# Second stage of a vision tower in pairs of tiles: fp32r passes of 256 tokens, and heads added by accumulating DMAs

**Trace summary.** How to read it: one execution, slowest core, us unless ns; L and a number is a source line. 1 busy time by engine, 2 the same in 40 slices (tenths; PEclk the granted TensorE clock), 3 DMA queues, 4 the chain that set the end, 5 groups by cost and what they waited for, 6 DMA issues and landing times.

```text
span 698.9 us, 17463 instructions
## 1 busy us (share of the span) xinstructions
PE 666.7 (95%) x6552; PEld 599.6 (86%) x6552; DVE 612.9 (88%) x1217; ACT 441.0 (63%) x880; POOL 252.3 (36%) x391
## 2 busy tenths in 40 slices
PE   5699999999999998899999999999999999999986
PEld 4678888888888877799999999999999999999975
DVE  5478888888888876499999999999999999999995
ACT  2244453535454442498777797777797777797771
POOL 1166666665666656122212222212222212222000
PEclk9699999999999999999999999999999999999998
DMA  9491212122221100000000000000000000000000
GB/s 257 144 337 51 94 49 92 48 90 64 74 89 49 52 26 11 18 9 16 16 9 8 16 15 15 15 0 15 15 15 15 15 0 15 15 15 10 8 8 5
DMA packets 17747, 31.72 MB, mean 45 GB/s; under 512 B 2902, under 2 KB 11008, under 8 KB 17008
## 3 DMA queue, kind: packets, MB, share of 16 engines
q1 hardware_dynamic: 17008, 31.07, 14.0%
q10 hardware_dynamic: 704, 0.19, 0.2%
HBM read 26.38 MB, written 4.85 MB: 45 GB/s over the span
## 4 chain that ended last, share of the span: by engine, by line
PE 56%; DVE 1%; issue 0%; POOL 0%; DVEq 0%; POOLq 0%
PE ps_s L203 18%; PE ps_o L1380 10%; PE ps_o L1399 9%; PE ps_yl L203 9%; PE ps_s L1390 5%; PE ps_x L210 1%; PE ps_x L211 1%; PE ps_x L212 1%; PE ps_x L1354 1%; DVE pair L1157 0%; DVE wT L1196 0%; DVE pair L1165 0%; DVE hid L1213 0%; DVE act_a L1205 0%; DVE hfT_lo L1134 0%
## 5 line engine op out<-in xcount | busy, mean ns | idle before, releaser
L1098 POOL TENSOR_TENSOR hxb<-hx,bd 128x256 f32<-128x256 f32 x19 | 15.8, 832 | 244.4 <-DVE res L1221 244.4
L493 POOL TENSOR_TENSOR diag<-nident,mx 112x448 bf16<-112x448 f32 x88 | 85.6, 994 | 28.5 <-DVE mx L597 28.5
L1165 DVE SCALAR_TENSOR_TENSOR pair<-pair,best,epair 128x1024 f32<-128x1024 f32 x76 | 95.7, 1276 | 0.0
L1157 DVE TENSOR_TENSOR pair<-sims 128x1024 f32<-128x1024 f32 x76 | 91.6, 1226 | 4.1 <-POOL heads_one L1090 3.5
L1314 ACT ACTIVATE epair<-epair,rz 128x1024 f32<-128x1024 f32 x76 | 87.5, 1151 | 3.5 <-DVE rz L1151 1.1
L1310 ACT ACTIVATE epair<-pair,neg_m 128x1024 f32<-128x1024 f32 x76 | 86.7, 1141 | 0.0
L1380 PE MATMUL ps_o<-wd,hid 128*128 128x256 f32 x304 | 70.7, 387 | 5.5 <-DVE hid L1213 5.5
L777 ACT ACTIVATE kT<-ps_x,bk 128x112 f32<-128x112 f32 x44 | 13.2, 351 | 97.8 <-PE ps_x L920 97.8
L203 PEld LDWEIGHTS ps_yl<-hfT,down 128*128 128x128 f32 x608 | 72.2, 195 | 2.0 <-issue 0.3
L203 PE MATMUL ps_yl<-hfT,down 128*128 128x128 f32 x608 | 72.3, 278 | 0.0
L203 PE MATMUL ps_s<-hfT,wg 128*128 128x128 f32 x608 | 71.1, 275 | 0.0
(11 more groups left out here) (136 smaller groups left out, 1453.6 us busy)
## 6 DMA issues: line engine op xcount, KB each, us to landing
xT<-in_xT SPq DMA_DIRECT2D x22, 336.0 KB, 4.5
xin<-in_x SPq DMA_DIRECT2D x22, 336.0 KB, 4.6
hx<-h_dram SPq DMA_DIRECT2D x19, 128.0 KB, 2.0
h_dram<-h SPq DMA_DIRECT2D x21, 111.0 KB
out<-res SPq DMA_DIRECT2D x18, 128.0 KB, 1.9
down<-in_down SPq DMA_DIRECT2D x1, 1024.0 KB, 7.7
wg<-in_wg SPq DMA_DIRECT2D x1, 1024.0 KB, 9.7
wu<-in_wu SPq DMA_DIRECT2D x1, 1024.0 KB, 9.7
```

What stands on the lines that cost most here:

```text
L493: pool.tensor_tensor(diag[0:C, heads, :], nident[:, :].unsqueeze(1).to_broadcast([C, HB, C]), mx[:, heads].unsqueeze(2).to_broadcast([C, H ...
L1157: dve.tensor_tensor(pair[:, n, :, :], sims[:, u, 0, n, 0:XR].unsqueeze(2).to_broadcast([128, XR, NK]), sims[:, u, 1, n, :].unsqueeze(1).to ...
L1165: dve.scalar_tensor_tensor(pair[:, n, :, :].rearrange("p a b -> p (a b)"), pair[:, n, :, :].rearrange("p a b -> p (a b)"), best[:, n, T8 - ...
```

**Timings so far.**

| | before |
|---|---|
| median of 3 runs | 702.48 us (700.53 to 704.99) |
| the profiled execution | 700.68 us, span 698.9 us |
| busy over the span | PE 95%, DVE 88%, ACT 63%, POOL 36% |
| busy in 450 to 500 us, inside the second stage | PE 50.00 us, DVE 49.16 us, ACT 40.62 us, POOL 14.83 us of 50 |
| chain that ended last | PE 56% of the span, DVE 1% |
| granted TensorE clock in 450 to 500 us | 1.00 |

**Reference program.**

```python
def _L0_ffn_ref(hidden_states, Wg, bg, Wu, bu, Wd, bd, Wq, keys, down_embed, up_embed):
    D = 256; RET = 128; NKEYS = 64; H = 4; KPH = 8
    b, t, d = hidden_states.shape
    q = (hidden_states @ Wq).reshape(b, t, 2, H, RET // 2)
    sim = jnp.einsum('btphn,hkpn->pbthk', q, keys)
    sc, ix = jax.lax.top_k(sim, KPH)
    ...
    scores, pk = jax.lax.top_k(all_sc, KPH)
    idx = jnp.take_along_axis(all_ix, pk, axis=-1)
    de = down_embed[idx]
    ue = up_embed[idx]
    w = jnp.einsum('btd,bthkd->bthk', hidden_states, de)
    w = jax.nn.silu(w) * jax.nn.softmax(scores, axis=-1)
    experts_states = jnp.einsum('bthk,bthkd->btd', w, ue)
    mlp = jax.nn.silu(hidden_states @ Wg + bg) * (hidden_states @ Wu + bu) @ Wd + bd
    return mlp + experts_states

def reference(x, ...):
    h = _L0_tok_ref(x, ...)
    h = h + _L0_attn_ref(_layernorm(h, axis=-1), ...)
    h = h + _L0_ffn_ref(_layernorm(h, axis=-1), ...)
    return h
```

**Patch.** The second stage is unrolled in full and goes over pairs of tiles. The gate, up and expert products are made for the 256 tokens of a pair, one half of the 1024 features in each step, as three fp32r passes (low weights by high tokens, high by high, high by low) in place of one fp32 matmul of 128 tokens. The high and low parts of the three weights are made at the end of the first stage, by ScalarE and VectorE. The picks of heads 0 and 2 write straight into `coef`, and heads 1 and 3 are added to them by accumulating DMAs that GpSimd issues; only the last tile adds them on VectorE. The unpicked rest goes into head 3 ahead of its DMA. The tokens are loaded twice, once for the norm and once for the residual, and the top keys of the first tile move from the end of the first stage into the second.

```diff
+NP = -(-NB // 2)
+HM = KF // 2
+PW = 2 * 128
...
-        def by_feature(pe, ps, w, ms):
-            for m in ms:
+        def width(p):
+            return min(NB - 2 * p, 2) * 128
+        def features(ps, p):
+            return ps[:, :, :].rearrange("p b (m w) -> p (b m) w", m=2)[:, :, 0:width(p)]
+        def by_feature(pe, ps, w_hi, w_lo, c):
+            p, half = c // 2, c % 2
+            w = width(p)
+            for i in range(HM):
+                m = half * HM + i
+                cols = slice(m * 128, (m + 1) * 128)
+                dst = ps[:, i // 2, (i % 2) * PW:(i % 2) * PW + w]
                 for k in range(KD):
-                    i = pe.matmul(ps[:, m // 4, (m % 4) * 128:(m % 4 + 1) * 128],
-                                  w[:, k, m * 128:(m + 1) * 128], hfT[:, k, :], start=k == 0, stop=k == KD - 1)
-            return i
+                    pe.matmul(dst, w_lo[:, k, cols], hfT_hi[:, p % 2, k, 0:w], start=k == 0, stop=False)
+                    pe.matmul(dst, w_hi[:, k, cols], hfT_hi[:, p % 2, k, 0:w], start=False, stop=False)
+                    last = pe.matmul(dst, w_hi[:, k, cols], hfT_lo[:, p % 2, k, 0:w], start=False, stop=k == KD - 1)
+            return last
+        def experts(pe, c):
+            pe.wait_ge(q["hi_ready"], c // 2 + 1)
+            pe.wait_ge(q["lo_ready"], c // 2 + 1)
+            if c:
+                pe.wait_ge(q["silu_ready"], c)
+            by_feature(pe, ps_e, down_hi, down_lo, c).then_inc(q["e_ps"], 1)
+        def ups_product(pe, c):
+            if c:
+                pe.wait_ge(q["up_ready"], c)
+            by_feature(pe, ps_u, wu_hi, wu_lo, c).then_inc(q["up_ps"], 1)
+        def gates_product(pe, c):
+            if c:
+                pe.wait_ge(q["gate_ready"], c)
+            if c >= 3:
+                pe.wait_ge(q["wT_ready"], c - 2)
+            by_feature(pe, ps_g, wg_hi, wg_lo, c).then_inc(q["gate_ps"], 1)
+        def transpose_pair(pe, p):
+            tiles = range(2 * p, min(2 * p + 2, NB))
+            pe.wait_ge(q["hf_ready"], tiles[-1] + 1)
+            if p:
+                pe.wait_ge(q["sims_ready"], 2 * p - 1)
             for k in range(KD):
+                for t in tiles:
+                    col = k * PW + t % 2 * 128
+                    i = pe.transpose(ps_m[:, col:col + 128], hf[:, t % 2, k * 128:(k + 1) * 128], ident[:, :])
+            i.then_inc(q["hfT_ps"], 1)
...
+        def round_hfT(act, p):
+            w = width(p)
+            act.wait_ge(q["hfT_ps"], p + 1)
+            if p >= 2:
+                act.wait_ge(q["gate_ps"], 2 * p - 2)
+                act.wait_ge(q["sim_ps"], 2 * p - 2)
+            act.activation(hfT_hi[:, p % 2, :, 0:w], by_k(ps_m, w), ACT.Copy).then_inc(q["hi_ready"], 1)
+        def split_hfT(dve, p):
+            w = width(p)
+            dve.wait_ge(q["hi_ready"], p + 1)
+            dve.tensor_tensor(hfT_lo[:, p % 2, :, 0:w], by_k(ps_m, w), hfT_hi[:, p % 2, :, 0:w],
+                              ALU.subtract).then_inc(q["lo_ready"], 1)
...
+                def low_wide(n, lo, w, hi):
+                    dve.wait_ge(wide_hi, n + 1)
+                    dve.tensor_tensor(lo[:, :, :], w[:, :, :], hi[:, :, :], ALU.subtract).then_inc(wide_lo, 1)
...
+                def round_wide(hi, w):
+                    act.wait_ge(w_b2, 16 * len(loads_b))
+                    act.activation(hi[:, :, :], w[:, :, :], ACT.Copy).then_inc(wide_hi, 1)
...
+                def add_heads(t, half, done):
+                    n = 2 * half + 1
+                    if half == 0:
+                        pool.wait_ge(q["picked_ready"], PH * t + n + 1)
+                    else:
+                        pool.wait_ge(q["rest_ready"], t + 1)
+                    pool.dma_start(coef[:, half, :], pair[:, n, :, :].rearrange("p a b -> p (a b)"),
+                                   accum_op=ALU.add).then_inc(done, 16)
...
+                for t in range(-1, NB):
+                    if 0 <= t < NB - 1:
+                        add_heads(t, 0, q["low_done"])
+                        add_heads(t, 1, q["high_done"])
+                    if t + 5 < NB:
+                        scale_shift_f(pool, t + 5)
+                    if t >= 0:
+                        residual_base(t)
...
+                def pick(t, n):
                     dve.wait_ge(q["epair_ready"], PH * t + n + 1)
-                    dve.scalar_tensor_tensor(pair[:, n, :, :].rearrange("p a b -> p (a b)"),
-                                             pair[:, n, :, :].rearrange("p a b -> p (a b)"), best[:, n, T8 - 1:T8],
+                    dst = pair[:, n, :, :].rearrange("p a b -> p (a b)")
+                    if n % 2 == 0:
+                        if t:
+                            dve.wait_ge(q["coefT_ps"], t)
...
-                def add_heads(t, j, u, n):
-                    dve.wait_ge(q["picked_ready"], PH * t + n + 2)
-                    if n and not isinstance(t, int):
-                        dve.wait_ge(q["sims_ready"], t + 2)
-                    a, b, done = (n, n + 1, q["half_ready"] if n else q["coef_ready"])
-                    dve.tensor_tensor(coef[:, n // 2, :], pair[:, a, :, :].rearrange("p a b -> p (a b)"),
-                                      pair[:, b, :, :].rearrange("p a b -> p (a b)"), ALU.add).then_inc(done, 1)
-                def rest_of(t, j, u):
+                                             ALU.is_ge, ALU.mult,
+                                             accum_out=picked[:, n:n + 1]).then_inc(q["picked_ready"], 1)
+                def add_last(t, half):
+                    n = 2 * half + 1
+                    dve.wait_ge(q["picked_ready"], PH * t + n + 1)
+                    if half:
+                        dve.wait_ge(q["rest_ready"], t + 1)
+                    dve.tensor_tensor(coef[:, half, :], coef[:, half, :],
+                                      pair[:, n, :, :].rearrange("p a b -> p (a b)"), ALU.add).then_inc(q["last_ready"], 1)
+                def rest_of(t):
                     dve.wait_ge(q["picked_ready"], PH * t + PH)
                     dve.tensor_reduce(picked_sum[:, :], picked[:, :], AX, ALU.add).then_inc(q["sum_ready"], 1)
-                def add_rest(t, j, u):
-                    dve.wait_ge(q["half_ready"], t + 1)
                     dve.wait_ge(q["sum_ready"], t + 1)
-                    dve.scalar_tensor_tensor(coef[:, 1, NE - 1:NE], coef[:, 1, NE - 1:NE], picked_sum[:, 0:1],
-                                             heads_one[:, :], ALU.subtract, ALU.add).then_inc(q["coef_ready"], 1)
-                def weights(t, j, u):
+                    dve.scalar_tensor_tensor(pair[:, PH - 1, XR - 1, NK - 1:NK], pair[:, PH - 1, XR - 1, NK - 1:NK],
+                                             picked_sum[:, 0:1], heads_one[:, :],
+                                             ALU.subtract, ALU.add).then_inc(q["rest_ready"], 1)
...
+                for t in range(-1, NB + 1):
+                    now, c = 0 <= t < NB, t + 2
+                    if now:
+                        top_keys(dve, t)
+                        top_pairs(dve, t)
+                    if t % 2 == 0 and t // 2 + 1 < NP:
+                        split_hfT(dve, t // 2 + 1)
+                    if t == -1:
+                        expert_silu(0)
+                    if now:
+                        pair_sums(t, 0)
+                        best_pairs(dve, t)
+                        relative(dve, t)
+                        pair_sums(t, 1)
+                    if c - 1 < 2 * NP:
+                        mlp_a(c - 1)
+                    if now:
+                        pair_sums(t, 2)
+                        normaliser(t)
+                    if t >= 1:
+                        weights(t - 1)
+                    if now:
+                        pair_sums(t, 3)
+                    if c - 1 < 2 * NP:
+                        mlp_b(c - 1)
+                    if now:
+                        pick(t, 0)
+                    if c < 2 * NP:
+                        expert_silu(c)
+                    if now:
+                        pick(t, 1)
+                    if t + 5 < NB:
+                        stats(dve, t + 5)
+                    if now:
+                        pick(t, 2)
+                    if t + 5 < NB:
+                        aggregate_f(dve, t + 5)
+                    if t >= 1:
+                        result(t - 1)
+                    if now:
+                        pick(t, 3)
+                        rest_of(t)
+                    if t == NB - 1:
+                        add_last(t, 0)
+                        add_last(t, 1)
...
+                for t in range(-1, NB):
+                    now, c = t >= 0, t + 2
+                    if t % 2 == 0 and t // 2 + 1 < NP:
+                        round_hfT(act, t // 2 + 1)
+                    if c - 1 < 2 * NP:
+                        gates(c - 1)
+                    if t == -1:
+                        norm_f(act, 2)
+                        norm_f(act, 3)
```

(213 more changed lines are left out.)

465 lines of the change are left out of this document (129 added, 336 removed).

**After the run.** Run time went up by 1.7%.

The changed kernel takes 715.26 us (median of four runs, 713.74 to 716.58), against 703.63 us before (also four; the table above has the first three): 1.7% slower, ratio 1.0171 (95% interval 1.0126 to 1.0216). The profiled execution took 716.58 us, its span is 714.8 us.

A forecast was written before the change was run, and what follows sets the result against it. The prediction took a new loop through the accumulating DMA to set 19.3 us per tile, saving 33 us over 19 tiles; with 10 us added for weight splitting and pipeline filling, 702.5 - 33 + 10 gave about 680 us, range 664 to 704.

The forecast's parts named there:

- The price of TensorE's work: Second stage: 72 fp32r passes of 256 columns cost 8.4 us, not 10.72; TensorE's tile falls to about 18.8 us.
- The price of VectorE's work: Second stage: VectorE loses two additions of heads, 2.4 us a tile, and falls to about 18.1 us.
- a new loop through the accumulating DMA and the transposes of the coefficients: Second stage: last pick, DMA (5.5 to 7 us), transposes, weights, next picks; 18.5 to 20 us, taken as 19.3.
- The rival that was named, a slow accumulating DMA: Second stage: DMA takes 8.5 us or more, loop 21.3 us, kernel about 717 us; slower given 0.16 overall.
- The filling of the pipeline: Before the second stage's first tile: a longer filling, costing about 8 us.
- the splitting of the weights: First stage: splitting three weights costs about 2 us.

**Why the prediction was wrong.**

The forecast was 680 us, faster; the kernel took 715.26 us against 703.63 us, 1.7% slower.

**The main cause.** VectorE and ScalarE wait for each other in a circle. VectorE's reciprocal `rz` of the softmax's sum releases ScalarE's scalings of the four heads, the last scaling releases VectorE's last pick (the choice of the best pairs of the fourth head), and behind that pick VectorE works its way to the reciprocal of the next tile. The circle is in the kernel before, too (timeline: start us, us, engine, line, instruction):

```profile
508.07 0.18 DVE L1151 RECIPROCAL rz<-zsum 128x4 f32<-128x4 f32 x1
...
516.93 1.15 ACT L1314 ACTIVATE epair<-epair,rz 128x1024 f32<-128x1024 f32 x1
...
519.76 1.28 DVE L1165 SCALAR_TENSOR_TENSOR pair<-pair,best,epair 128x1024 f32<-128x1024 f32 x1
...
529.06 0.18 DVE L1151 RECIPROCAL rz<-zsum 128x4 f32<-128x4 f32 x1
```

There it is 10.0 us from the reciprocal to the end of the last scaling, and 9.3 us from the last pick to the next reciprocal: 19.3 us, hidden in a tile of 21.05 us. The new order makes it longer. ScalarE's part is now 10.95 us, with the copy of the up product (1.5 us) between its scalings. VectorE's part stays at 9.3 us: an addition of heads and the product with the coefficients have left it, but the third pair sum and the first MLP product now stand ahead of the reciprocal. So every tile takes at least 20.2 us by that circle, however short TensorE's work is. And the norm of a later tile stands last in ScalarE's round (its work for one tile): for it TensorE waited about 3.4 us in every second tile, ran the next product at a granted clock of 0.59, and that tile took about 22.4 us. So nearly all that the change takes off TensorE and VectorE became waiting. With the reciprocal alone put ahead of the third pair sum and the MLP product the kernel took 678.59 us, 36.7 us less; with the norm alone made early 702.56 us, 12.7 us less, and nearly all tiles at 20.2 to 20.3 us; with both 674.50 us.

**The price of TensorE's work was right.** The prediction took 72 fp32r passes at 0.117 us and came to 18.8 us per tile. The passes do start 0.12 us apart in the second stage, and with both instructions moved, TensorE runs without a gap at 18.77 us per tile. The gain was there and did not come through.

**The price of VectorE's work was right too.** It lost the two additions of 1.22 us per tile and was to fall to 18.1 us; with both instructions moved it is busy for 269.69 us of 280, 18.1 us per tile. In the kernel as changed its busy share in the second stage fell from 98% (49.16 us of 50 us before) to 86% (256.72 us of 300 us), which is the mark of an engine that waits.

**The step that failed is the choice of the loop.** The prediction said that a new loop through the accumulating DMA and the transposes of the coefficients would set 18.5 to 20 us per tile, and took 19.3; the tiles took 20.2 and about 22.4 us. With the 4.6 us that the DMA took, that loop comes to 17.1 to 17.6 us, an estimate with the prediction's own 12.5 to 13 us for the rest, and with the same DMAs and both instructions moved the tile took 18.77 us: it did not set the pace. The prediction did not follow the circle between VectorE and ScalarE; it only noted that ScalarE's busy time stays below that of the others. That its 19.3 us is also the length of this circle in the kernel before is chance. ScalarE is busy for 72% of the second stage after the change (214.72 us of 300 us), but its queue is in order, and it is waited for at its end. The order in which the new program calls the reciprocal stood in the diff. The Trainium skill says of ScalarE, VectorE and GpSimd that their queues are strict FIFO (PSUM — Partial Sum Buffer, section "Engine vs sequencer instructions"). The traces agree: the norm's input was ready at 502.9 us, but it started at 516.62 us, when the last scaling ahead of it was done; moved up in the queue, right behind the exponential of the best scores, it started some 14 us earlier in the tile.

**The rival that was named, a slow accumulating DMA, did not happen.** The time it gave, 717 us, was nearly met, but by another cause. The DMA was estimated at 5.5 to 7 us, landed 4.6 us after its issue, and TensorE waited for it 7.3 us in the whole run. With the additions put back on VectorE the kernel took 731.68 us, 16.4 us more. So the DMAs are worth about 0.9 us per tile, even in a kernel whose pace another loop sets. The Trainium skill gives 2.0 us plus the bytes over 436 GB/s for a DMA that GpSimd issues (DMA: Bandwidth & Descriptors, section "Anatomy of one DMA — SWDGE (gpsimd) path"); that would be an estimate of 3.2 us for these 512 KB. The accumulating ones here took 4.6 us, so for them the measurement decides.

**The clock was left out.** TensorE's gaps of 3.4 us were followed by passes 0.21 us apart instead of 0.12, which is the lower of the clock's two levels, 1.2 and 2.4 GHz; over that gate product the granted clock was 0.59 of full speed. With 24 passes put into each gap, whose results nobody reads, the clock stayed full and the kernel took 706.13 us, 9.1 us less, with the norm just as late in ScalarE's order. About 9 us of the loss is thus the lower clock, a consequence of the gap.

**The filling of the pipeline was sized too small.** The prediction allowed 10 us for the splitting of the weights and the longer start. The first tile ended its picks 15.7 us later than before (327.73 against 312.05 us): the second stage opened 3.25 us later (its first instruction at 297.53 us, not 294.28 us), and the first tile took 12.4 us more within it. The tail, from the last picks to the end, grew by 2.7 us. The 674.50 us with both instructions moved still hold the late start: there the first tile ended its picks at 328.7 us. That the last pair, with 128 tokens only, adds to the tail was not tried.

**What to carry to other kernels.**

Before pricing a new schedule by the fullest engine, follow each value that goes from one in-order engine to another and back, and add up what the program puts between: the longest such loop is a bound, however idle its engines look. A loop that the fullest engine hides in the kernel before, here 19.3 us under 21.05 us, comes to light when that engine gets faster. A tiny instruction that releases a long round elsewhere (here a reciprocal of 0.18 us) belongs as early in its queue as its inputs allow, ahead of wide work that nobody is waiting for. A profile in which every engine's busy share falls while the span grows, and whose chain changes engine all the time, asks for that search.

**What the runs showed of the hardware.**

An accumulating DMA of 512 KB from SBUF to SBUF, issued by GpSimd, landed 4.5 to 5.1 us after its issue, in which GpSimd spent 0.88 us; with 36 of them in the kernel VectorE's picks took no longer (1.28 us on the mean before and after). In the changed kernel the granted clock fell to 0.59 over a gate product behind a wait of 3.4 us; in the kernel with the reciprocal alone made early, whose waits were 0.6 us in most pairs, it stayed at 1.00 from 340 to 620 us.
